# Routing of the first tokens in one group of twelve tiles, the class rows' sums moved earlier, and the last stores on ScalarE's queue

### Which function is being tuned?

```python
h = _L0_tok_ref(x, tok_W, tok_gamma)              # patches @ W, layer norm
h = concatenate([broadcast(cls_tok), h], axis=1)  # 257 rows an image
h = h + attention(_layernorm(h), w_qkv, w_out, b_out)
h = h + _L0_ffn_ref(_layernorm(h), gamma, beta, router_w, W1, W2)

def _L0_ffn_ref(x, gamma, beta, router_w, W1, W2):
    xn = (x - mu) * rsqrt(var + EPS) * gamma + beta
    probs = softmax(einsum('btd,ed->bte', xn, router_w) / TEMP)
    w, idx = top_k(probs, 2)
    wdense = sum(one_hot(idx, 8) * w[..., None], axis=-2)
    h = silu(einsum('btd,edf->betf', xn, W1))
    y = einsum('betf,efd->betd', h, W2)
    return einsum('bte,betd->btd', wdense, y) + x
```

### What was edited?

- The router's choice is made in two groups (tiles 0 to 12, 12 to 17) in place of three, and the ranks are split at tile 12 in place of 8. The first group's work moves from steps 57 to 66 to steps 68 to 75, with rank sums in banks of their own.
- The class rows' weighted sum moves from step 67 to the end of step 63, and the class rows' steps behind it move with it.
- GpSimd no longer multiplies the normalised rows by `gamma` and adds `beta`. The rows are stored without them, and ScalarE applies both (`gcol`, `bcol`, one number per partition) when it copies the gathered, transposed rows, in two operations of 128 x 128 in place of one of 128 x 256.
- The last two images' stores and the class rows' stores move from SyncE's queue, where they stood behind the weights' loads, to ScalarE's queue.

```diff
@@ -36,8 +36,7 @@
 LAG = 7
 
 
-TOPS = ((0, 8), (8, 14), (14, 17))
-GROUPS = ((0, 8), (8, 17))
+GROUPS = ((0, 12), (12, 17))
...
@@ -375,12 +376,11 @@
         plan("base", 25, 74, 77)
         plan("xnt", 26, 73, 76)
         plan("xnt_copy", 27, 74, 76)
-        plan("scale", 27, 75, 77)
-        plan("lg", 27, 68, 75, 77)
-        plan("base_out", 26, 76, 78)
-        plan("xn_out", 28, 76, 78)
-        AT_TURN, AT_PV, AT_SEL, AT_OCC, AT_OP, AT_POST, AT_U2, AT_BASE, AT_CLG = 61, 67, 69, 70, 71, 72, 73, 74, 75
-        AT_TOP, AT_EXP, AT_PICK, AT_RANK, AT_COUNT, AT_ROWS, AT_TOP1 = 57, 58, 59, 61, 62, 65, 75
+        plan("lg", 27, 75, 77)
+        plan("base_out", 26, LAST, LAST + 1)
+        plan("xn_out", 28, LAST, LAST + 1)
+        AT_TURN, AT_PV, AT_OM, AT_SEL, AT_OCC, AT_OP, AT_POST, AT_U2, AT_BASE, AT_CLG = 61, 63, 65, 66, 67, 68, 69, 70, 71, 72
+        AT_TOP, AT_SHARE, AT_PICK, AT_RANK = 68, 69, 70, 71
...
@@ -478,6 +480,16 @@
                 with eng.Fori(0, (t1 - t0) // 2, 1) as i:
                     body(2 * i + t0, t0 % 2)
                     body(2 * i + (t0 + 1), (t0 + 1) % 2)
+
+        def store_base(eng, i):
+            eng.wait_ge(base_ready, 2 * i + 2)
+            dst = out[i * NTOK + 1:(i + 1) * NTOK, :].rearrange("(t p) d -> p t d", t=2)
+            eng.dma_start(dst, h1[:, i % 2, :, :]).then_inc(base_out[i % 2], 16)
+
+        def store_xn(eng, i):
+            eng.wait_ge(u2_ready, 2 * i + 2)
+            dst = xn_rows[i * NP_:(i + 1) * NP_, :].rearrange("(t p) d -> p t d", t=2)
+            eng.dma_start(dst, xn[:, i % 2, :, :]).then_inc(xn_out[i % 2], 16)
 
...
-            sp.dma_start(out[0:ROWS, :].rearrange("(b n) d -> b n d", n=NTOK)[:, 0, :], h1c[:, :]).then_inc(tail_out, 16)
-            sp.dma_start(out[ROWS:ROWS + P, :], h1[:, (B - 1) % 2, 0, :]).then_inc(tail_out, 16)
-            sp.wait_ge(cxn_ready, 1)
-            sp.dma_start(xn_rows[B * NP_:ROWS, :], xnc[:, :]).then_inc(tail_out, 16)
...
-            def scale_xn(i):
-                _, full, _, n = m_of("xnt", i)
-                pool.wait_ge(full, n + 1)
-                tile = xn[:, i % 2, :, :]
-                step.done(pool.tensor_tensor(out=tile, in0=tile, in1=gam_f[:, :].unsqueeze(1).to_broadcast([P, 2, D]),
-                                             op=ALU.mult))
-                pool.tensor_tensor(out=tile, in0=tile, in1=bet_f[:, :].unsqueeze(1).to_broadcast([P, 2, D]),
-                                   op=ALU.add).then_inc(xn_ready, 1)
...
-                    _, full, _, n = m_of("c_xnt", 0)
-                    pool.wait_ge(full, n + 1)
-                    step.done(pool.tensor_tensor(out=xnc[:, :], in0=xnc[:, :], in1=gam_f[0:B, :], op=ALU.mult))
-                    pool.tensor_tensor(out=xnc[:, :], in0=xnc[:, :], in1=bet_f[0:B, :], op=ALU.add).then_inc(cxn_ready, 1)
...
-                if k == AT_EXP:
-                    exp_router(0)
...
@@ -887,36 +865,49 @@
                     m, full, free, n = m_of("c_sel", 0)
                     act.wait_ge(full, n + 1)
                     act.activation(occ[:, :, :], m[:, 0:KC * B].rearrange("p (c b) -> p c b", c=KC), ACT.Copy).then_inc(free, 1)
-                if k == 72:
-                    make_u2(B - 2)
                 if k == AT_U2:
                     act.wait_ge(c_post, 1)
                     act.activation(xnc[:, :], h1c[:, :], ACT.Identity, bias=rp[0:B, 2, 3, 0:1],
                                    scale=rp[0:B, 2, 2, 0:1]).then_inc(cu2_ready, 1)
                 if k == AT_BASE:
-                    copy_xnt(B - 2)
-                    make_base(B - 2)
                     act.wait_ge(c_base, 1)
                     act.activation(h1c[:, :], h1c[:, :], ACT.Identity, bias=rp[0:B, 2, 5, 0:1],
                                    scale=rp[0:B, 2, 4, 0:1]).then_inc(cbase_ready, 1)
+                if k == AT_TOP + 1:
+                    exp_router(0)
                 if k == AT_CLG:
                     m, full, free, n = m_of("c_xnt", 0)
                     act.wait_ge(full, n + 1)
                     act.activation(xntc[:, :, :], m[:, 0:KC * B].rearrange("p (k b) -> p k b", k=KC), ACT.Copy).then_inc(free, 1)
+                    make_u2(B - 2)
+                if k == 74:
+                    copy_xnt(B - 2)
+                    make_base(B - 2)
+                    act.wait_ge(cu2_ready, 1)
+                    act.dma_start(xn_rows[B * NP_:ROWS, :], xnc[:, :]).then_inc(tail_out, 16)
+                    store_xn(act, B - 2)
+                if k == 75:
                     make_u2(B - 1)
                 if k == 76:
                     copy_xnt(B - 1)
-                    exp_router(1)
+                    store_xn(act, B - 1)
                     make_base(B - 1)
-
-            exp_router(2)
+                    store_base(act, B - 2)
+                    act.wait_ge(cbase_ready, 1)
+                    act.dma_start(out[0:ROWS, :].rearrange("(b n) d -> b n d", n=NTOK)[:, 0, :], h1c[:, :]).then_inc(tail_out, 16)
+                    store_base(act, B - 1)
+                    act.dma_start(out[ROWS:ROWS + P, :], h1[:, (B - 1) % 2, 0, :]).then_inc(tail_out, 16)
+
+            exp_router(1)
 
             act.activation(unused[:, :], tab[:, 0:1], ACT.Silu)
 
             def copy_xgt(t, par):
                 wait(act, x_turned, t + 1)
-                act.activation(xgt[:, par, :, :], bank[4][:, 0:D].rearrange("p (k q) -> p k q", k=KC),
-                               ACT.Copy).then_inc(xgt_ready, 1)
+                for k in range(KC):
+                    last = act.activation(xgt[:, par, k, :], bank[4][:, k * P:(k + 1) * P], ACT.Identity,
+                                          bias=bcol[:, k:k + 1], scale=gcol[:, k:k + 1])
+                last.then_inc(xgt_ready, 1)
...
-            def rows_of(n, picks=(0, 1)):
+            def rows_of(n):
 
                 t0, t1 = GROUPS[n]
-                for k in picks:
+                for k in range(2):
                     dve.tensor_tensor(out=ohp[:, 17 * k + t0:17 * k + t1, :],
                                       in0=popf[:, k, t0:t1].unsqueeze(2).to_broadcast([P, t1 - t0, P]),
                                       in1=tab[:, T_I128:T_I128 + P].unsqueeze(1).to_broadcast([P, t1 - t0, P]),
...
-                if k == 72:
-                    normal(B - 1, 3)
+                if k == AT_TOP:
+                    dve.wait_ge(kr_ready, B)
+                    dve.wait_ge(h_ready, B + 1)
+                    taken(dve, "v", B - 1)
+                    for b in range(GROUPS[0][1] // 2):
+                        taken(dve, "lg", b)
+                    top_start(0)
+                if k == AT_SHARE:
                     m, full, free, n = m_of("c_op", 0)
                     dve.wait_ge(full, n + 1)
                     dve.wait_ge(h_ready, 2)
                     dve.tensor_tensor(out=h1c[:, :], in0=m[0:B, 0:D], in1=hcb[:, :], op=ALU.add).then_inc(free, 1)
                     taken(dve, "c_op", 0)
                     moments(3, [h1c[:, :]], mv[:, 3, 1], ch_stats)
+                    top_share(0)
+                    top_pick(0, 0)
+                if k == AT_PICK:
+                    top_pick(0, 1)
+                if k == 72:
+                    normal(B - 1, 3)
+                    count(0)
+                if k == 73:
+                    m, full, free, n = m_of("c_lg", 0)
+                    dve.wait_ge(full, n + 1)
+                    dve.tensor_tensor(out=lgt[0:B, TILES, :], in0=m[0:B, 0:E], in1=r_shift[0:B, :], op=ALU.add).then_inc(free, 1)
                 if k == 74:
                     residual(B - 1)
                     stats_h1(B - 1)
-                if k == AT_CLG:
+                    ranks(0)
+                if k == 75:
                     copy_lgt(B - 2)
-                    m, full, free, n = m_of("c_lg", 0)
-                    dve.wait_ge(full, n + 1)
-                    dve.tensor_tensor(out=lgt[0:B, TILES, :], in0=m[0:B, 0:E], in1=r_shift[0:B, :], op=ALU.add).then_inc(free, 1)
+                    rows_of(0)
                 if k == 77:
                     copy_lgt(B - 1)
-                if k == AT_TOP:
-                    dve.wait_ge(kr_ready, B)
-                    dve.wait_ge(h_ready, B + 1)
-                    taken(dve, "v", B - 1)
-                    for b in range(TOPS[0][1] // 2):
-                        taken(dve, "lg", b)
-                    top_start(0)
-                if k == AT_PICK:
-                    top_share(0)
-                    top_pick(0, 0)
-                if k == AT_PICK + 1:
-                    top_pick(0, 1)
-                if k == AT_COUNT:
-                    count(0)
-                if k == AT_COUNT + 1:
-                    ranks(0)
-                if AT_ROWS <= k < AT_ROWS + 2:
-                    rows_of(0, (k - AT_ROWS,))
-                if k == AT_TOP1:
-                    for b in range(TOPS[1][0] // 2, TOPS[1][1] // 2):
-                        taken(dve, "lg", b)
-                    top_start(1)
```

(92 more changed lines are left out.)

9 lines of the change are left out of this document (3 added, 6 removed).

### Where does the old version spend its time?

The page is one execution under the profiler, slowest core; times in us unless marked ns, Lnnn a source line. Parts: engine busy times, 40 slices in busy tenths (PEclk is TensorE's granted clock), DMA queues, the critical chain, the costliest instruction groups (busy, mean ns, idle before and its releaser), DMA issues.

```text
span 632.4 us, 12917 instructions
## 1 busy us (share of the span) xinstructions
PE 560.9 (89%) x4609; PEld 458.9 (73%) x4610; DVE 312.3 (49%) x674; ACT 211.9 (34%) x345; POOL 281.5 (45%) x383
## 2 busy tenths in 40 slices
PE   2879899999999998794159999999999999999993
PEld 2766556666767665463049999999999999999992
DVE  7454476878887878866892222222222222222210
ACT  2522354656565656533102111212111221112120
POOL 3374444475657541147022444454444544444522
PEclk9987699999999999897559999999999999999998
DMA  9500000000001022359901222222222222222221
GB/s 219 187 2 1 1 5 3 2 20 18 19 20 36 21 85 86 90 163 395 345 25 22 38 36 39 33 33 37 38 41 33 33 35 40 36 38 33 33 25 18
DMA packets 27090, 37.71 MB, mean 60 GB/s; under 512 B 2712, under 2 KB 22960, under 8 KB 27056
## 3 DMA queue, kind: packets, MB, share of 16 engines
q1 hardware_dynamic: 18400, 25.24, 12.0%
q0 software_dynamic: 7680, 10.49, 10.5%
q10 hardware_dynamic: 976, 1.51, 1.0%
HBM read 27.38 MB, written 9.58 MB: 58 GB/s over the span
## 4 chain that ended last, share of the span: by engine, by line
PE 77%; DVE 13%; issue 4%; POOL 2%; ACT 2%; ACTq 1%; POOLq 0%; DVEq 0%
PE m_ps L1413 23%; PE s_ps L1413 22%; PE o_ps L1413 16%; PE st_ps L1413 12%; DVE mx L1009 3%; PE o_ps L1764 1%; ACTq L463 1%; ACT xt L745 1%; DVE h L1049 1%; DVE ot L1035 1%; PE m_ps L1614 1%; PE m_ps L1521 1%; DVE oq L1039 1%; DVE vals L1361 0%; DVE oc L1042 0%
## 5 line engine op out<-in xcount | busy, mean ns | idle before, releaser
L707 POOL DMA_INDIRECT out<-yb,s_idx x40 | 75.6, 1890 | 102.1 <-DVE yb L1375 100.7
L1009 DVE TENSOR_REDUCE mx<-s_ps 128x4 f32<-128x1024 f32 x64 | 77.8, 1216 | 54.5 <-PE s_ps L1413 54.4
L1413 PE MATMUL s_ps<-kr,qm 32*128 32x256 f32 x512 | 78.5, 427 | 10.1 <-DVE mx L1009 10.0
L800 ACT ACTIVATE pt<-st_ps 128x1024 f32<-128x1024 f32 x60 | 61.4, 1023 | 60.0 <-PE st_ps L1413 60.0
L1413 PEld LDWEIGHTS s_ps<-xgt,w1c 128*128 128x128 f32 x640 | 76.7, 197 | 1.9 <-ACT xgt L918 0.9
L1413 PE MATMUL s_ps<-xgt,w1c 128*128 128x128 f32 x640 | 77.0, 280 | 0.5 <-ACT xgt L918 0.5
L1413 PEld LDWEIGHTS st_ps<-xgt,w1c 128*128 128x128 f32 x640 | 74.5, 192 | 2.0 <-ACT xgt L918 1.0
L1413 PE MATMUL st_ps<-xgt,w1c 128*128 128x128 f32 x640 | 74.8, 275 | 0.7 <-ACT xgt L918 0.7
L1413 PE MATMUL m_ps<-w_sb,ht 128*128 x320 | 72.4, 379 | 0.0
L1413 PE MATMUL o_ps<-w_sb,ht 128*128 x320 | 72.4, 379 | 0.0
L1413 PEld LDWEIGHTS s_ps<-kr,qm 32*128 32x128 f32 x512 | 46.9, 197 | 33.4 <-DVE mx L1009 19.9
(11 more groups left out here) (274 smaller groups left out, 809.5 us busy)
## 6 DMA issues: line engine op xcount, KB each, us to landing
w_sb<-w SPq DMA_DIRECT2D x16, 1024.0 KB, 8.6
out<-h SPq DMA_DIRECT2D x8, 256.0 KB, 4.6
xn_rows<-xn SPq DMA_DIRECT2D x8, 256.0 KB, 5.2
xin<-x SPq DMA_DIRECT2D x8, 128.0 KB, 4.3
xin<-x ACTq DMA_DIRECT2D x8, 128.0 KB, 5.6
wq_raw<-w_qkv SPq DMA_DIRECT2D x1, 768.0 KB, 7.2
xg<-xn_rows,g_idx POOLq DMA_INDIRECT x40, 2.8
out<-yb,s_idx POOLq DMA_INDIRECT x40, 4.1
```

What stands on the lines that cost most here:

```text
L707: pool.indirect_dma_start(out[:, :], bass.IndirectOffsetOnAxis(s_idx[:, par, :], 0), yb[:, par, :], None, compute_op=ALU.add).then_inc(y_a ...
L800: act.activation(pt[:, n % 4, :, :, :].rearrange("p r t q -> p (r t q)"), st_of(n)[:, :], ACT.Exp, scale=1.0 / HD ** 0.5).then_inc(exp_don ...
L1009: dve.tensor_reduce(out=mx[:, i % 2, :, col0:col0 + 2], in_=s_ps[:, :].rearrange("p (r t k) -> p t r k", r=2, t=2), op=ALU.max, axis=AX.X) ...
L1413: return pe.matmul(out_, lhs, rhs, start=start, stop=stop)
```

### What were the times without the change?

| | before |
|---|---|
| median of 3 runs | 628.98 us |
| the profiled execution | 634.4 us, span 632.4 us |
| TensorE (PE) busy | 560.9 us (89%) |
| VectorE (DVE) busy | 312.3 us (49%) |
| GpSimd (POOL) busy | 281.5 us (45%) |
| ScalarE (ACT) busy | 211.9 us (34%) |

### What was expected?

The change was taken to act at the seam between attention and experts, where no engine is full for long. Terms: 4 + 1.3 - 1 + 5.5 + 1.6 - 2 - 0.2 = 9.2 us gained, so 619.8 us, 8 times in 10 between 612 and 626.

### What happened to the run time?

The edit saved 0.61% of the run time.

The changed kernel takes 625.9 us (median of 20 runs, 623.19 to 633.89) against 630.28 us before (median of 20 runs, 626.17 to 634.71). The ratio is 0.9939, with a 95% interval of 0.9919 to 0.9958: about 3.8 us gained, where 9.2 us were forecast. (The medians are 4.4 us apart; the ratio leaves out executions in a slower state, as the one of 633.89 us.) The profiled execution takes 623.19 us, its span 621.4 us.

What follows compares the result with a forecast made beforehand.

Steps and rivals of the forecast that it cites:

- won by fewer tiles at the end: In the tail, five tiles instead of nine in the last row masks and ranks: 1.6 us gained.
- should push the last normalisations by about 1 us: After the last scores: the first-half routing, larger by half, mostly fits beside full TensorE but delays the normalisations; 1 us lost.
- 5.5 us gained: In the tail: without the second group of six tiles, the last logits are copied at 295.1 instead of 300.6 us.
- 4 us gained: Up to the last scores: removing the first group's small VectorE operations, about 5 us, behind which TensorE waits, gains 4 us.
- 1.3 us gained: Class rows' weighted sum, 2.7 us of TensorE, moves one stretch earlier, where a wait for ScalarE hides part; 1.3 us gained.
- "2 us" for the stores on ScalarE's queue: In the tail: ScalarE issues seven stores ahead of the last exponential, which should come 2 us late.
- The split copy of the expert input: At the experts: splitting the copy in two lies in ScalarE's slack and costs 0.2 us once.

### Why was the prediction wrong in size?

A step is one of the eight rounds of attention work for an image. The marks are VectorE's maxima over a step's scores; the last is that of step 63, and the last attention product ends 22 to 24 us behind it. All stretches are of single profiled executions.

**What was forecast and what came.** 9.2 us were forecast (619.8 us); 3.8 us came (ratio 0.9939). The direction and the range, 612 to 626 us, held, with 625.9 us at its edge; the size was less than half of the forecast.

**The main cause.** The move of the first routing group pays 2.75 us in steps 55 to 63 and gives them back in front of the last output projection. VectorE does the group's two choices, 96 elements per partition in each operation, ahead of the last normalisations. With the move the last normalised tile is ready 4.19 us after the last attention product (279.07 - 274.88) instead of 1.57 (285.08 - 283.51). TensorE waits 2.37 us for it; the granted clock during the projection is 0.50, the 1.2 GHz level, where it was 1.00, the 2.4 GHz level, before the change, and the projection takes 3.75 us instead of 1.97. Shown by undoing that part: with eight tiles' routing back in steps 57 to 66, and the other nine chosen behind the last logits, the projection took 1.96 us and began 25.90 us after the last maximum instead of 28.15, the steps took 26.76 us instead of 24.00, and the stretch from step 55 to the first expert product was 92.42 us instead of 92.50. That kernel took 624.05 us (ratio 0.9898, 0.9834 to 0.9961), no slower than the whole change. The forecast had counted 4 - 1 + 1.6 = 4.6 us for the move: won in the steps, lost at the last normalisations, won by fewer tiles at the end. So about 4.5 us of the forecast gain are missing here.

**The step that failed: "should push the last normalisations by about 1 us".** It was 2.6 us, and the forecast had no term for the clock, which took 1.8 us more. The busy share that it argued from (3.85 of 8 us) was that of a stretch which ends before the last normalisations. The group's second half falls into the next stretch, where VectorE is busy for 7.14 of 8 us. With eight products of no use that kept TensorE busy (three ahead of the rank sums, five in the wait), the projection was back at 1.89 us and the first expert product came 1.4 us earlier, while the tile was no earlier; that is the clock's part by itself. With the second choice alone moved behind the last normalisation, the projection began 1.77 us earlier and the first expert product came 2.9 us earlier, both counted from step 55.

**"5.5 us gained" at the copy of the last logits.** The queue behind which the logits waited did go: they had been ready for 5.7 us before VectorE copied them, and are now copied 0.03 us after TensorE ends. But the forecast took the time at which TensorE has them from the trace before, and that time moved from 33.75 to 39.87 us after the last maximum. The copy comes 39.90 us after the last maximum, before the change 39.43.

**"4 us gained" up to the last scores.** The mechanism was right and the term too large: 2.75 us. VectorE is busy for 18.43 us there instead of 22.55, 4.1 us less, but not all of that stood on the path. A part of the shortfall is the clock: in three other traces with the same work the steps took 23.5 us.

**"1.3 us gained" by the class rows' sum.** Missed: about 0.7 us were lost. TensorE waited 1.09 us for ScalarE's exponential before and 1.10 us after, although the sum had been put ahead of that wait:

```profile
265.46 1.13 PE L1413 MATMUL s_ps<-qm,km 32*128 32x256 f32 x8 [1.09 <-ACT pt L800]
...
258.71 1.13 PE L1384 MATMUL s_ps<-qm,km 32*128 32x256 f32 x8 [1.10 <-ACT pt L780]
```

The exponential needs scores that stand behind the sum in TensorE's own order, so the wait moved along with it. The last attention product was over 22.35 us after the last maximum before and 23.82 us after, but the clock was lower at the start of that stretch too. Two further traces compare better, with nearly the same granted clock there (0.59 and 0.62 in the first 4 us) and the same 26.76 us in steps 55 to 63: the kernel before without GpSimd's scaling took 23.48 us, and the changed kernel with the first group put back, which has the class rows' steps moved, 24.18 us. The class rows' output product, 1.03 us, now stands ahead of the last attention product.

**"2 us" for the stores on ScalarE's queue.** Right in kind, too large: the exponential waited 1.17 us after VectorE's subtraction was done. With the four output stores put behind it, the exponential came 0.83 us after the copy of the logits instead of 1.88, and the first expert product 0.77 us earlier from step 55. A part of this goes back to GpSimd: two of its small operations took 1.41 and 1.61 us instead of 0.20 and 0.22 beside VectorE's row masks, and ScalarE waited 1.84 us for them before it made the last image's output rows, which the last stores carry.

**The parts that held.** Five tiles instead of nine behind the last mask gave 1.47 us (13.43 us from the last mask to the finished lists instead of 14.90; 1.6 forecast). The split copy of the expert input cost at most 0.15 us once, and the expert tiles still come every 7.245 us. GpSimd's scaling did slow VectorE: without it the four slow operations took 0.21 us each, 3.8 us less in all. That part alone, in the kernel before, took 626.63 us (ratio 0.9972, 0.9942 to 1.0003) and brought the first expert product 2.05 us nearer to the last maximum. From step 55 that is 92.63 us, where the whole change gives 92.50 and the kernel before 94.67. In these traces the moves of the routing, the class rows and the stores together add 0.13 us up to there; the times of the two kernels (626.63 and 625.9 us) have overlapping intervals and don't part them.

The Trainium skill ("SBUF — State Buffer", section "SBUF: two separate sides") states that VectorE and GpSimd share one pair of ports as an exclusive lock, and that an operation of VectorE with two inputs in SBUF takes it against one of GpSimd that reads SBUF. The traces agree in both directions: 0.21 us became 1.74 us beside GpSimd operations of 0.71 and 1.25 us, and GpSimd's 0.20 us became 1.41 us beside row masks of 1.7 us.

**What stays open.** The stretches account for 2.75 - 0.58 = 2.2 us, and the timing gives 3.8 us (2.6 to 5.1, the ratio's interval times 630.28 us). The trace of the kernel before had the higher clock behind the last maximum (0.90 in 4 us; 0.72 after the change, 0.59 without the scaling). With the 1.13 us that this stretch took longer in the trace without the scaling, the gain would be 3.3 us; that is an estimate from single traces. In the profiled pair the first expert tile was 1.74 us shorter after the change. That tile took 5.22 or 5.23 us in four of the seven traces of kernels that hold the change or a part of it, and 6.66 to 7.32 us in the other three. Whether the change makes the quick start more frequent can't be told from one trace of each.

### What carries over to other kernels?

Work that is moved into an engine's pauses must be laid against that engine's busy share in the very slices up to the next thing others wait for, not against an average just before it; here the two choices of twelve tiles, put ahead of the last normalisations, undid 2.75 us won elsewhere. A wait that ends on an engine's own later result doesn't hide work put ahead of it in that engine's order. When a queue ahead of a result is removed, ask what then brings the result itself, and whether what follows an idle time of TensorE will run at the lower clock. Before a stretch of one trace is compared with that of another, compare the granted clock in both.

### What did the runs show of the hardware?

- An idle time of 2.37 us of TensorE (pauses of 0.94 and 0.36 us went before it) was followed by eight 128x128x256 products in 3.75 us, one of 0.93 or 0.95 us by the same products in 1.97 and 1.96 us, and one of 1.79 us by 3.62 us. With products of no use in the wait they took 1.89 us. The kernel that did so had a ratio of 0.9900 (0.9842 to 0.9958).
- The same instructions take different times from one execution to the next by the granted clock: the stretch from the first to the ninth maximum, which no kernel here changes, took 32.02, 25.23, 29.37 and 27.96 us in four traces. Two single profiles can differ by 11 us where the kernels differ by 4. The Trainium skill ("TensorE: Matmul & The Clock Gate", section "What's actually happening") says that the number of slow products at a kernel's start varies from run to run for the same kernel. These traces show such a variation in the middle of the kernel; its start was not compared.
- ScalarE issued a store of 256 KB in 0.37 to 0.40 us while the weights filled the DMA engines (a share of 1.02). On SyncE's queue, behind the weights' own issues, the same stores had taken 0.71 to 3.80 us to issue.
